# Layer 0 of a graph network: ranks and node comparisons one group further on, and the sums of the second pass copied by ScalarE and added by GpSimd

**Profile.** The page is one execution under the profiler, slowest core; times in us unless marked ns, Lnnn a source line. Parts: engine busy times, 40 slices in busy tenths (PEclk is TensorE's granted clock), DMA queues, the critical chain, the costliest instruction groups (busy, mean ns, idle before and its releaser), DMA issues. The chain is left out here.

```text
span 7213.9 us, 122567 instructions
## 1 busy us (share of the span) xinstructions
PE 5129.1 (71%) x33267; PEld 3423.7 (47%) x33268; DVE 3807.8 (53%) x13853; ACT 1902.4 (26%) x6034; POOL 4132.7 (57%) x4218
## 2 busy tenths in 40 slices
PE   1566666666666666777299995278189998699996
PEld 1344444443333334777166554267155554465555
DVE  5566666555655555888533435733833433523334
ACT  1234444444444442000311110134311110311103
POOL 1456666665555443000477776767377777577773
PEclk6789999899999888999699997699599998799998
DMA  6423333333333333776699762167466664566663
GB/s 151 137 71 96 96 102 97 98 102 102 106 107 108 107 107 121 205 205 193 216 302 275 231 203 83 42 177 204 136 203 201 205 205 151 192 194 212 204 201 98
DMA packets 927911, 1126.96 MB, mean 156 GB/s; under 512 B 220692, under 2 KB 791933, under 8 KB 927524
## 3 DMA queue, kind: packets, MB, share of 16 engines
q1 hardware_dynamic: 423730, 663.56, 29.7%
q0 software_dynamic: 132000, 264.37, 12.2%
q10 hardware_dynamic: 371794, 194.27, 10.0%
HBM read 744.65 MB, written 364.83 MB: 154 GB/s over the span
## 5 line engine op out<-in xcount | busy, mean ns | idle before, releaser
L870 POOL DMA_INDIRECT work<-table,src_t x2097 | 1999.9, 954 | 673.6 <-issue 632.8
L907 POOL DMA_INDIRECT bucket_rows<-work,idx x1564 | 1535.3, 982 | 1099.9 <-ACT idx L1042 669.5
L1406 PE MATMUL pp<-shared 128*128 128x504 bf16 (+6 forms) x9990 | 1917.9, 346 | 247.8 <-DVE shared L1958 134.4
L1406 PEld LDWEIGHTS pp<-shared 128*128 128x128 bf16 x9990 | 946.6, 99 | 1056.1 <-DVE shared L1958 142.0
L1823 DVE TENSOR_TENSOR acc<-acc,pp 128x396 f32<-128x396 f16 x391 | 222.2, 568 | 1084.2 <-PE pp L1306 1084.2
L1942 DVE TENSOR_TENSOR acc<-acc,pp 128x80 f32 x525 | 124.7, 238 | 1124.3 <-PE pp L1389 1109.5
L1389 PE MATMUL pp<-work 128*128 128x80 f32 x4194 | 568.8, 280 | 168.4 <-DMA work<-table,src_t 154.1
L1389 PEld LDWEIGHTS pp<-work 128*128 128x128 f32 x4194 | 551.4, 197 | 275.0 <-DMA work<-table,src_t 220.2
L1054 ACT ACTIVATE shared<-pp 128x490 bf16<-128x490 f32 (+11 forms) x1128 | 573.2, 548 | 364.7 <-PE pp L1337 361.6
L1290 PE MATMUL pp<-acc 128*128 128x130 f32 x3128 | 519.8, 318 | 63.1 <-DMA acc<-table 50.4
L1382 PE MATMUL pp<-shared 128*128 128x130 f32 x3520 | 454.2, 282 | 133.7 <-DVE shared L1911 133.7
(11 more groups left out here) (403 smaller groups left out, 7779.7 us busy)
## 6 DMA issues: line engine op xcount, KB each, us to landing
shared<-bucket_rows SPq DMA_DIRECT2D x220, 520.0 KB
shared<-counts SPq DMA_DIRECT2D x126, 882.0 KB
shared<-counts SPq DMA_DIRECT2D x126, 840.0 KB
work<-table,src_t POOLq DMA_INDIRECT x2097
expert_rows<-zeros ACTq DMA_DIRECT2D x65, 516.0 KB
shared<-counts SPq DMA_DIRECT2D x42, 798.0 KB
shared<-counts SPq DMA_DIRECT2D x42, 787.5 KB
shared<-in_L_gnn_W SPq DMA_DIRECT2D x248, 128.0 KB
```

What stands on the lines that cost most here:

```text
L870: pool.indirect_dma_start(out=msg[:, i % SLOTS, k, :], out_offset=None, in_=table, in_offset=bass.IndirectOffsetOnAxis(ap=src_t[:, at:at + ...
L907: pool.indirect_dma_start(out=bucket_rows, out_offset=bass.IndirectOffsetOnAxis(ap=idx[:, s, k:k + 1], axis=0), in_=rows0[:, s % 3, k, :], ...
L1406: i = pe.matmul(bank[c][:, 0:COLS[n]].rearrange("p (k w) -> p k w", w=PACK * w), x3(b, h)[:, part3, :], ring[:, q % RING, 0:TB * COLS[n]]. ...
```

**Old kernel.**

- median of 3 runs: 7218.53 us
- profiled execution: its time / its span: 7215.67 / 7213.9 us
- mean granted TensorE clock: 0.897 of full
- busy share: PE, DVE, ACT, POOL: 71%, 53%, 26%, 57%
- DMA, mean: 156 GB/s
- stretch 1000 to 2000 us (first pass): PE, DVE, ACT, POOL busy; clock: 640, 599, 453, 609 us; 0.93
- stretch 3000 to 3300 us (second pass): PE, DVE, ACT, POOL busy; clock: 236, 254, 0, 0 us; 1.00

**Computes.**

```python
def weighted_midpoint_spmm(x_hyp, c, rows, cols, vals):
    gamma = 2.0 / jnp.clip(1.0 - c * jnp.sum(x_hyp * x_hyp, axis=-1, keepdims=True), EPS)
    gx = gamma * x_hyp
    num = jax.ops.segment_sum(vals[:, None] * gx[cols], rows, num_segments=N_NODES)
    den = jax.ops.segment_sum(vals * (gamma[:, 0] - 1.0)[cols], rows, num_segments=N_NODES)[:, None]
    ...
    return mobius_scalar_mul(0.5, num / den, c)
...
x = _layernorm(x + _L0_gnn_ref(x, src, dst, edge_weight), axis=-1)
```

**Change tried.** In the first pass each turn of group g now keeps the counts and makes the ranks of group g+2 (before: g+1), spreads the nodes of g+3 (before: g+2) and compares those of g+2 (before: g+1). TensorE takes the rows of g+1 at the beginning of its turn and makes the ranks at its end, with the counts before the ranks. In the second pass VectorE only compares; ScalarE copies a turn's four sums from PSUM to `unit_sum`, one of two buffers, and GpSimd adds them to `acc`.

```diff
--- before.py
+++ after.py
@@ -247,6 +247,7 @@
         rows2 = part(shared, 0, (R2, LU * 2, T0W))
         hot2 = part(shared, R2 * LU * 2 * T0W, (2, LU * 2, P))
         assert R2 * LU * 2 * T0W + 2 * LU * 2 * P <= NCOL + PACK * wide
+        unit_sum = part(work, 0, (2, LU, T0W))
         iota_one = part(work, 2066, (P,))
         acc_rows = acc[:, 0:NT * T0W].rearrange("p (t d) -> p t d", d=T0W)
 
@@ -364,6 +365,8 @@
         node_ps = [pp[2], pp[3]]
 
         row_at = lambda t, k: t[:, k // 2 * 512 + k % 2 * T0W:k // 2 * 512 + (k % 2 + 1) * T0W]
+        by_bank = lambda t: t[:, :].rearrange("p (a n) -> p a n", a=2)[:, :, 0:2 * T0W]\
+            .rearrange("p a (k d) -> p a k d", k=2)
         picked_ps = pp[0]
         unit_ps = [pp[0], pp[3]]
         along_ps = pp[1][:, 0:512]
@@ -394,6 +397,7 @@
         before_up, before_kept = sem("before_up"), sem("before_kept")
         pos_made, tiles_counted, POS0, TILE0 = sq_made, sq_summed, NB, NB
         acc_zero, ZERO0 = bucket_step, 15
+        unit_kept, KEPT0 = before_kept, NG
         unit_summed, SUMMED0 = bucket_mm, 5
         hot2_ready, bucket_added, HOT20, BUCKET0 = bucket_hot, rank_read, NG, NG
         cols_ready, spread, hot0_ready, route0 = sem("cols_ready"), sem("spread"), sem("hot0_ready"), sem("route0")
@@ -923,6 +927,19 @@
             extra_windows(pool, scatter_extra)
             pool.wait_ge(layer_done, 1)
             pool.memset(acc[:, ZEROED:ACC2], 0.0).then_inc(acc_zero, 1)
+
+            def add_sums(i):
+                _, at = nc.values_load_multi_w_load_instructions(
+                    tile_row[0:1, LU * i:LU * (i + 1)], engines=[mybir.EngineType.Pool], min_val=0, max_val=NT * T0W,
+                    skip_runtime_bounds_check_because="a unit's tile is a count of at most all the tiles")
+                pool.wait_ge(unit_kept, KEPT0 + i + 1)
+                for u in range(LU):
+                    pool.wait_ge(bucket_added, BUCKET0 + LU * i + u)
+                    pool.tensor_tensor(acc[:, ds(at[u], T0W)], acc[:, ds(at[u], T0W)], unit_sum[:, i % 2, u, :], ALU.add)\
+                        .then_inc(bucket_added, 1)
+            pool.wait_ge(acc_zero, ZERO0 + 2)
+            for i in range(I2):
+                add_sums(i)
             pool.iota(pair_id, [[NPAD, 2], [1, NT]], base=0, channel_multiplier=NT,
                       allow_small_or_imprecise_dtypes=True).then_inc(pool_const, 1)
             batches(pool, scale_rows(0, 0))
@@ -1067,8 +1084,9 @@
 
             def rows_by_source(g, s, turn, n, stored):
                 if there(g + 1):
-                    keep_before(g, s)
                     weigh(g + 1, (s + 1) % SLOTS, turn + (s + 1) // SLOTS)
+                if there(g + 2):
+                    keep_before(g + 2, s + 2)
                 if stored is not None and stored >= 0:
                     store_counts(g, s, turn, stored)
                 if n is not None:
@@ -1084,6 +1102,8 @@
 
             def layer0_rows():
                 act.wait_ge(w_down, NQ)
+                keep_before(0, 0)
+                keep_before(1, 1)
                 weigh(0, 0, 0)
                 spans(act, rows_by_source)
                 extra_windows(act, rows_extra)
@@ -1147,6 +1167,12 @@
 
             layer0_rows()
 
+
+            for i in range(I2):
+                act.wait_ge(unit_summed, SUMMED0 + i + 1)
+                act.wait_ge(bucket_added, BUCKET0 + max(LU * (i - 1), 0))
+                act.activation(unit_sum[:, i % 2, :, :].rearrange("p (a k) d -> p a k d", a=2), by_bank(unit_ps[i % 2]),
+                               ACT.Copy).then_inc(unit_kept, 1)
 
             def squares0(b, s, turn):
                 after(act, reduced, b - 1)
@@ -1306,6 +1332,8 @@
                 pe.matmul(ranks, unit_h, unit_base_h.unsqueeze(1).to_broadcast([P, KC, NBK]), start=False, stop=True).then_inc(ranked, 1)
 
             def count_before(g, s):
+                pe.wait_ge(bucket_hot, g + 1)
+                after(pe, before_kept, g)
                 pe.matmul(before_ps, ident_h, seen[:, s % 2, :], start=True, stop=False)
                 for k in range(KC):
                     i = pe.matmul(before_ps, ident_h, bucket_oh[:, s % 3, k, :], start=False, stop=(k == KC - 1))
@@ -1341,13 +1369,13 @@
             def products0(g, s, turn, n, stored):
                 next_of = lambda n: ((s + n) % SLOTS, turn + (s + n) // SLOTS)
                 if there(g + 1):
-                    rank_in(g + 1, next_of(1)[0])
-                    count_before(g + 1, next_of(1)[0])
                     take_group(g + 1, *next_of(1))
+                    count_in(g + 1, next_of(1)[0])
+                if there(g + 3):
+                    rel_of(g + 3, next_of(3)[0])
                 if there(g + 2):
-                    rel_of(g + 2, next_of(2)[0])
-                if there(g + 1):
-                    count_in(g + 1, next_of(1)[0])
+                    count_before(g + 2, next_of(2)[0])
+                    rank_in(g + 2, next_of(2)[0])
                 if n is not None:
                     count_units(g, s, turn, n)
 
@@ -1365,9 +1393,12 @@
                 pe.wait_ge(s, n)
             rel_of(0, 0)
             pe.wait_ge(bucket_step, 15)
+            count_before(0, 0)
             rank_in(0, 0)
-            count_before(0, 0)
             rel_of(1, 1)
+            count_before(1, 1)
+            rank_in(1, 1)
+            rel_of(2, 2)
             take_group(0, 0, 0)
             count_in(0, 0)
             spans(pe, products0)
@@ -1376,7 +1407,7 @@
 
             for i in range(I2):
                 pe.wait_ge(hot2_ready, HOT20 + i + 1)
-                pe.wait_ge(bucket_added, BUCKET0 + max(LU * (i - 1), 0))
+                pe.wait_ge(unit_kept, KEPT0 + max(i - 1, 0))
                 for u in range(LU):
                     for j in range(2):
                         m = pe.matmul(row_at(unit_ps[i % 2], u), hot2[:, i % 2, 2 * u + j, :], rows2[:, i % R2, 2 * u + j, :],
@@ -1809,7 +1840,8 @@
                 dve.tensor_copy(cols[:, s % 2, :], edge_cols[:, 2, ds(g * KC, KC)]).then_inc(cols_ready, 1)
 
             def buckets_of(g, s):
-                after(dve, ranked, g - 1)
+                after(dve, before_up, g - 2)
+                after(dve, ranked, g - 2)
                 dve.tensor_tensor(bucket_oh[:, s % 3, :, :], iota_b[:, 0:NBK].unsqueeze(1).to_broadcast([P, KC, NBK]),
                                   edge_cols[:, 0, ds(g * KC, KC)].unsqueeze(2).to_broadcast([P, KC, NBK]), ALU.is_equal).then_inc(bucket_hot, 1)
 
@@ -1820,6 +1852,7 @@
 
             def rank_of(g, s):
                 dve.wait_ge(ranked, g + 1)
+                dve.wait_ge(pos_made, g + POS0)
                 dve.tensor_tensor(ranked_oh, bucket_oh[:, s % 3, :, :], ranks, ALU.mult).then_inc(rank_read, 1)
 
             def count_of(g, s):
@@ -1844,16 +1877,18 @@
 
             def compare(g, s, turn, n, stored):
                 slot_of = lambda n: (s + n) % SLOTS
-                if there(g + 1):
-                    nodes_of(g + 1, slot_of(1))
-                if there(g + 3):
-                    columns(g + 3, slot_of(3))
                 if there(g + 2):
-                    buckets_of(g + 2, slot_of(2))
+                    nodes_of(g + 2, slot_of(2))
+                if there(g + 4):
+                    columns(g + 4, slot_of(4))
                 if there(g + 1):
                     rank_of(g + 1, slot_of(1))
-                    count_of(g + 1, slot_of(1))
+                if there(g + 3):
+                    buckets_of(g + 3, slot_of(3))
+                if there(g + 1):
                     row_of(g + 1)
+                if there(g + 2):
+                    count_of(g + 2, slot_of(2))
                 if n is not None:
                     unit_hots(g, s, turn, n)
 
@@ -1883,11 +1918,15 @@
             columns(1, 1)
             buckets_of(0, 0)
             buckets_of(1, 1)
+            buckets_of(2, 2)
             nodes_of(0, 0)
             columns(2, 2)
             rank_of(0, 0)
+            row_of(0)
             count_of(0, 0)
-            row_of(0)
+            nodes_of(1, 1)
+            columns(3, 3)
+            count_of(1, 1)
             spans(dve, compare)
             extra_windows(dve, compare_extra, begin_extra)
             dve.wait_ge(hist_summed, NG + 1)
@@ -1911,21 +1950,8 @@
                 dve.tensor_tensor(hot2[:, i % 2, :, :], iota_one.unsqueeze(1).to_broadcast([P, LU * 2, P]),
                                   rows2[:, i % R2, :, T0W - 1].unsqueeze(2).to_broadcast([P, LU * 2, P]), ALU.is_equal).then_inc(hot2_ready, 1)
 
-            def add_sums(i):
-                _, at = nc.values_load_multi_w_load_instructions(
-                    tile_row[0:1, LU * i:LU * (i + 1)], engines=[mybir.EngineType.DVE], min_val=0, max_val=NT * T0W,
-                    skip_runtime_bounds_check_because="a unit's tile is a count of at most all the tiles")
-                dve.wait_ge(unit_summed, SUMMED0 + i + 1)
```

(10 more changed lines are left out.)

**Outcome.** New time over old: 0.9423, so faster.

The changed kernel took 6803.57 us, the median of 8 runs, beside 7218.83 us for the kernel before in 8 runs: a ratio of 0.9423, with a 95% interval of 0.9413 to 0.9433. That is 415 us less.

A forecast was written before the change was run, and what follows sets the result against it. Pool was taken as the next limit, by its scatters in the first pass and its additions in the second. 7218 - 385 - 20 = 6813, rounded up to 6830 us, with a range of 6700 to 7010 us.

The forecast's parts named there:

- 385 were forecast: First pass: Pool's scatter groups fall from 6.74 to an estimated 5.75 us each, 2250 us in all, about 385 us less.
- 20 of gain were forecast: Second pass: taking the additions off DVE, with ACT copying and Pool adding, saves 20 us over 220 turns.
- The 17 us added to the sum: Whole kernel: the sum of 6813 us was rounded up to 6830 us for the tail and a deeper pipeline's filling.
- The first pass waits in a ring: First pass: PE's ranks wait for ACT's counts, kept behind evictions (342.5 us of waits); DVE waits 945.0 us for ranks.
- Pool's scatters are the next limit: First pass after the change: Pool's four scatters and four issue gaps bound a group at 5.27 us, 2060 us in all.
- 0.48 us for TensorE, the evictions and the clock: First pass: PE, with evictions and lower-clock stretches, stands a little above Pool's 5.27 us, giving 5.75 us a group.
- the forecast's own four and four: First pass: four scatters of 982 ns and four issue gaps of 0.34 us make Pool's 5.27 us a group.
- Pool's additions take 2.2 to 2.5 us a turn: Second pass: Pool's four dependent additions, 0.56 us each, become the new limit at 2.2 to 2.5 us a turn.
- The 0.3 us that the prediction allowed for a start and a semaphore: Second pass: estimated start and semaphore cost of each Pool addition, on top of 0.26 us for 130 elements.
- The strongest way to a slower end: Second pass: Pool additions of 1 us add about 300 us; first pass gives only 200 us; 7320 us. Slower chance 0.05.

**Why the prediction was right, and where two of its terms were not.**

The forecast was 6830 us, with a range of 6700 to 7010 us, and the kernel took 6803.57 us, 0.9423 of before. That the total came so close is luck, since two errors went opposite ways: the first pass gained 558 us where 385 were forecast, and the second lost 141 us where 20 of gain were forecast. With the first error alone the sum would have been 6830 - 173 = 6657 us, below the range. The 17 us added to the sum for the tail and the filling of a deeper pipeline had no row behind them, and no run tried them.

**The first pass waits in a ring, and the change opens it: right.** The step was that TensorE makes the ranks only behind ScalarE's copy of the counts, that VectorE waits for the ranks, and GpSimd (Pool) in the end for them all. With the first pass changed alone, the kernel took 6679.03 us beside 7232.94. The main cause of the whole gain is that the places of a group's edges are ready when Pool comes to scatter it: Pool's wait for them fell from 583.7 to 26.8 us, 557 us less, and VectorE's for the ranks from 945 us to under 90. With the counts, the bucket comparisons and the ranks moved as in the change and the node comparisons left at the group they had, the kernel took 6815.98 us, 0.9428 of before, where the whole change gives 0.9423. So the node comparisons were no part of the ring. It stays open how much is due to the group's distance and how much to the new order of TensorE's and ScalarE's turns, since every run with the one had the other. That ScalarE's evictions, ahead of its copy of the counts, were a link is read from the waits of before; no run tried it by itself.

**Pool's scatters are the next limit: right, but too much was put on top of them.** Four scatters and four issue gaps gave 5.27 us a group. The prediction added 0.48 us for TensorE, the evictions and the clock, and that term was wrong: the measured figure is (1572.9 + 503.5) / 391 = 5.31 us. The other engines had room: ScalarE waited 760 us for scatters to land, and TensorE for ScalarE. The 0.44 us too many, over 391 groups, are 172 us, which is the error of 173 us in this term. The 5.31 us are not quite the forecast's own four and four: a scatter took 1006 ns and not 982, and the gap 0.30 us and not 0.34.

**Pool's additions take 2.2 to 2.5 us a turn: wrong, for a wait that was not in the sum.** By itself an addition was sized well. It takes 0.44 us and about 0.18 us pass until the next may start, 0.62 us, or 2.5 us for four, at the upper end of the forecast. The 0.3 us that the prediction allowed for a start and a semaphore came from no row; beside its 0.26 us for the elements, these traces show 0.36. What was left out is that VectorE's comparison holds up one addition a turn, in the mean, from 0.44 to 1.18 us. It read both of its inputs from SBUF while Pool's additions read SBUF too, and the addition that began during it ended just behind it. The turn became 3.22 us, where before, with the additions on VectorE, it had been 2.62. With the comparison's constant input moved to PSUM and nothing else changed, the comparison took 1.23 us, no addition was over 0.47 us, the turn was 2.49 us and the kernel took 6651.49 us, 165 us less. The second pass was then 20 us shorter than before, as the prediction had counted. The Trainium skill, page "SBUF — State Buffer", section "Who interferes with whom", says that a DVE (VectorE) instruction with two SBUF inputs contends with a GpSimd instruction that reads SBUF, because its second input comes through a read interface that the two share, and that one with at most one SBUF input outside the two-port modes does not. These traces agree on both: 1.18 us against 0.44 us with two, 0.44 us with one.

**The strongest way to a slower end: its direction was right for the second pass.** It was that Pool's additions take 1 us each and lengthen the second pass by 300 us, while the first gives back only 200 us. With the second pass changed alone the kernel took 7371.81 us, 1.95% more than before. But its additions took 0.62 us in the mean, not 1 us, the pass grew by 141 us, and the first pass gained four times as much.

So the change is a gain of 7.6% and a loss of 1.95%. The kernel with the first half alone, 6679 us, is faster than the whole; with the input in PSUM the second half too gives a little, 6651 us.

**What to carry to other kernels.**

Where every engine waits and none is full, look for a result that is made and used in the same turn and make it one turn earlier. The next limit can then be estimated from the count, duration and issue gap of the engine with the most work left; here that gave 5.27 us a group, and 5.31 were measured. When work moves to GpSimd, look at what VectorE runs beside it: here a comparison with both inputs in SBUF held up GpSimd's additions, from 0.44 to 1.18 us, and moving its constant input to PSUM freed them. Run the halves of a change apart, since a good total can hide a half that loses.

**What the hardware showed that was not expected.**

- An addition of 128x130 floats on GpSimd takes 0.44 us, and 0.17 to 0.23 us pass before the next one that waits for it begins. VectorE took 0.29 us for it, with one input in PSUM.
- The same addition, begun while a comparison of VectorE with both inputs in SBUF ran, took 1.18 us in the mean and ended 0.27 to 0.33 us behind it, in all of the 196 cases between 2350 and 2990 us. The comparison itself took 1.30 us in the 176 turns in which it began during an addition, and 1.22 us in the 21 others. With one of its inputs in PSUM it took 1.23 us and held up nothing.
- The scatters' mean was 982 ns in the two kernels with the first pass of before, and 1005 to 1010 ns in the four with the ranks further on. The cause was not tried. It is worth about 24 ns x 1564 = 38 us.
